# Second attention pass by once-fetched tiles and SyncE copies; fewer lone tiles in the convolutions

### What is the reference?

```python
edge_index = stack([src, dst])
x = layernorm(x + L0(edge_index, x))             # additive attention, summed by dst
x = layernorm(x + L1(x, edge_index, edge_attr))  # query/key/value attention, 4 heads
x = layernorm(x + L2(x, edge_index))             # edge MLP, summed by src
x = layernorm(x + L3(x, edge_index, weight))     # two graph convolutions

def L1(x, ...):
    Q, K, V = x @ Wq, x @ Wk, x @ Wv
    attn = leaky(sum(Q[dst] * K[src], -1) * SCALE + edge_attr @ We)
    w = exp(attn - max(attn)); w = w / segment_sum(w, dst)[dst]
    agg = segment_sum(V[src] * w, dst) @ Wo + bo
    return relu(concat([x, agg]) @ Wm + bm)

def gcn_layer(x, row, col, ew, W, b):            # twice in L3
    h = x @ W
    return segment_sum(h[row] * (dis[row] * ew * dis[col])[:, None], col) + b
```

### Which lines change?

The second attention pass fetches 784 tiles (782 and padding) once each into 16 slots; SyncE copies the slot that a step needs into the ring of 16 step rows, 128 KB each time, by the table that the first pass uses. GpSimd waits before it overwrites a slot until the steps that use it are copied (`free_dram`), and counts landed tiles by pairs. The columns of source numbers by step (`src_i`) and ScalarE's index copies fall away; the rings have moved within the arena. In the convolutions every 97th tile (8 of 782) is fetched row by row, all 128 rows by SyncE.

```diff
-RUN = 48
+RUN = 96
 SPAN = RUN + 1
 LONE = ET // SPAN
+KV_SLOTS = 16
+KV_GROUPS = KV_SLOTS // G
...
             def _(pool):                                  # second attention pass
...
-                edge_rounds(pool, lambda i, g, past, left: gather(pool, i, g, past, t1, 2 * D, l1_placed))
+                def half_landed(h):
+                    j, second = h // 2, h % 2
+                    before = 16 * TILES // RING if second else 0
+                    pool.wait_ge((tile_in if second else gathered)[j % RING], before + 32 * (j // RING + 1))
+                    pool.sem_inc(l1_landed, 1)
+                for t in range(TILES):
+                    j = t // G
+                    if t % G == 0 and j >= KV_GROUPS:
+                        n = j - KV_GROUPS
+                        if n % ROW_REGS == 0:
+                            end = min(n + ROW_REGS, FREE_FROM)
+                            pool.reg_load(loaded[0:end - n], kv_free[:, n:end])
+                        pool.reg_alu(bounded, loaded[n % ROW_REGS], 0, ALU.max)
+                        pool.wait_ge(l1_copied, pool.snap(bounded, min_val=0, max_val=GROUPS - 1) + 1)
+                        pool.sem_inc(rounds, 1)
+                    if t % 2 and t >= 5:
+                        half_landed((t - 5) // 2)
+                    at = (t + ONCE_FROM) % KV_SLOTS * 2 * D
+                    q_.indirect_dma_start(kv_slots[:, at:at + 2 * D], None, t1, bass.IndirectOffsetOnAxis(
+                        ap=src_t[:, t:t + 1].bitcast(U32), axis=0)).then_inc((tile_in if t % G >= 2 else gathered)[j % RING], 16)
+                for h in range((TILES - 1 - 5) // 2 + 1, TILES // 2):
+                    half_landed(h)

             def _(sp):
...
+                def copies(m, later_rows=True):
+                    begun = not isinstance(m, int) or m > 0
+                    sp.reg_load(regs, kv_tile[0:1, bass.ds(m * RING * G, RING * G)])
+                    for g in range(RING):
+                        if g % 2 == 0 and (begun or g) and (g == 0 or later_rows):
+                            sp.wait_ge(l1_hotT, m * RING + g)
+                            sp.sem_inc(rounds, 1)
+                            rows(m * RING + g + 2, 1 - g // 2)
+                        if begun:
+                            sp.wait_ge(l1_wide, m * RING + g - RING + 1)
+                            sp.sem_inc(rounds, 1)
+                        if g:
+                            sp.wait_ge(l1_rows[g - 1], m * (16 * G) + 16 * G)
+                            sp.sem_inc(l1_copied, 1)
+                        elif begun:
+                            sp.wait_ge(l1_rows[RING - 1], m * (16 * G))
+                            sp.sem_inc(l1_copied, 1)
+                        sp.reg_alu(first, regs[g * G + G - 1], 1, ALU.logical_shift_right)
+                        sp.reg_alu(bounded, first, ONCE_FROM // 2, ALU.max)
+                        sp.wait_ge(l1_landed, sp.snap(bounded, ...) - (ONCE_FROM // 2 - 1))
+                        sp.sem_inc(rounds, 1)
+                        for u in range(G):
+                            sp.reg_alu(slot_reg, regs[g * G + u], KV_SLOTS - 1, ALU.bitwise_and)
+                            slot = sp.snap(slot_reg, min_val=0, max_val=KV_SLOTS - 1)
+                            sp.dma_start(kv_rows[:, g * G + u, :], kv_slots[:, bass.ds(slot * (2 * D), 2 * D)]).then_inc(l1_rows[g], 16)
...
             def step(i, g, past, left):                   # VectorE
-                    arrived(dve, i, g)
+                    dve.wait_ge(l1_rows[g], 16 * G * (i + 1))
...
+                    dve.wait_ge(l1_placed, k + 1)
                     ch(v.tensor_add(lg[:, g, 0, :], lg[:, g, 0, :], bias_now[:, g, :]))
...
                 def _(sp):                                # convolutions
-                        for p in range(SP_ROWS):
+                        lone = CSLOTS + n % LONE_SLOTS
+                        for p in range(P):
                             if p % ROW_REGS == 0:
-                                numbers(sp, regs, n, p, min(p + ROW_REGS, SP_ROWS))
-                            fetch(sp, regs, n, p, sp_row_in)
-                        sp.wait_ge(sp_row_in, 16 * SP_ROWS * (n + 1))
-                        sp.sem_inc(sp_tile_in, 1)
+                                sp.reg_load(regs, lone_src[0:1, n * P + p:n * P + p + ROW_REGS])
+                            row = sp.snap(regs[p % ROW_REGS], min_val=0, max_val=NP - 1)
+                            sp.dma_start(conv_ring[p:p + 1, lone * D:(lone + 1) * D], table[bass.ds(row, 1), :]).then_inc(row_in, 16)
+                        sp.wait_ge(row_in, 16 * P * (n + 1))
+                        sp.sem_inc(lone_in, 1)
```

More of the change, by code:

```diff
@@ L51 @@
 LONE_SLOTS = 12
-SP_ROWS, ROW_REGS = 64, 16
+ROW_REGS = 16
 RTILE_GROUPS = -(-(ET - LONE) // CG)
@@ L80 @@
 ONCE_GROUPS = ONCE // G
+TILES = TILE_GROUPS * G
+KV_SLOTS = 16
+KV_GROUPS = KV_SLOTS // G
 LOOKUP_AT = 188
@@ L160, in build @@
         step_tile_dram = nc.dram_tensor("step_tile_dram", [COLS], I32, kind="Internal").ap()
+        free_dram = nc.dram_tensor("free_dram", [TILE_GROUPS], I32, kind="Internal").ap()
         step_node_dram = nc.dram_tensor("step_node_dram", [COLS], I32, kind="Internal").ap()
@@ L167, in build @@
         tab = sb("tab", [P, NT, AW])
-        arena = sb("arena", [P, NT * 3 * D // 2 + RING * G * 2 * D])
+        ARENA = NT * 3 * D // 2 + RING * G * 2 * D
+        arena = sb("arena", [P, ARENA + COLS])
         look = arena[:, 0:NT * D].rearrange("p (t c) -> p t c", t=NT)
-        hotT_f = arena[:, NT * D:NT * D + RING * G * P].rearrange("p (a e) -> p a e", a=RING)
+        kv_slots = arena[:, NT * D:NT * D + KV_SLOTS * 2 * D]
+        kv_rows = arena[:, ARENA + COLS - RING * G * 2 * D:ARENA + COLS].rearrange("p (s d) -> p s d", s=RING * G)
+        assert NT * D + KV_SLOTS * 2 * D <= ARENA + COLS - RING * G * 2 * D
         ring = arena[:, NT * 3 * D // 2:NT * 3 * D // 2 + RING * G * 2 * D].rearrange("p (s d) -> p s d", s=RING * G)
@@ L184, in build @@
         neg_max = sb("neg_max", [P, NT + G - 1])
-        src_i = sb("src_i", [P, COLS], I32)
+        tile_numbers = arena[0:1, ARENA:ARENA + ET].bitcast(I32)
         rel = sb("rel", [P, COLS])
@@ L195, in build @@
         bias_now = sb("bias_now", [P, RING, G * H])
-        hot = sb("hot", [P, RING, G, P], BF16)
+        hots = sb("hots", [P, 2 * RING * G * P], BF16)
+        hot = hots[:, 0:RING * G * P].rearrange("p (a b c) -> p a b c", a=RING, b=G)
         hotf = sb("hotf", [P, RING, G, P])
-        hotT = sb("hotT", [P, RING, G * P], BF16)
+        hotT = hots[:, RING * G * P:2 * RING * G * P].rearrange("p (a e) -> p a e", a=RING)
+        hotT_f = hots.bitcast(F32)[:, :].rearrange("p (a e) -> p a e", a=RING)
         wide = sb("wide", [P, RING, G, AW])
@@ L316, in build @@
         rs_row = rs[0:1, :, :].rearrange("p a b -> p (a b)").bitcast(I32)
-        FREE_FROM = TILE_GROUPS - ONCE_GROUPS
+        FREE_FROM = TILE_GROUPS - KV_GROUPS
         EARLY_STEPS = (3 * D + 2 * AW) // (RING * G) * RING * G
@@ L321, in build @@
         assert FREE_FROM + STEPS - EARLY_STEPS <= NT * 2 * H
+        kv_tables = tabf[0:1, COLS * H:COLS * H + STEPS + FREE_FROM].bitcast(I32)
+        kv_tile, kv_free = kv_tables[:, 0:STEPS], kv_tables[:, STEPS:STEPS + FREE_FROM]
+        assert COLS * H + STEPS + FREE_FROM <= NT * 3 * EH // 2
         walk_i = sb("walk_i", [P, SB], I32)
@@ L330, in build @@
         slots_out = sem("slots_out", False)
-        gcount = [0]
         v, s_, t_, q_ = nc.vector, nc.scalar, nc.tensor, nc.gpsimd
@@ L343, in build @@
         node_out, steps_got, keys_done, tiles_done = sem("node_out"), sem("steps_got"), sem("keys_done"), sem("tiles_done")
-        src_ready, rows_ready, keys_made = sem("src_ready"), sem("rows_ready"), sem("keys_made")
-        (src_T, src_kept, rel_T, rel_kept, ew_T, ew_kept, attr_T, attr_kept) = (
-            sem(f"rows_{n}") for n in ("src_T", "src_kept", "rel_T", "rel_kept", "ew_T", "ew_kept", "attr_T", "attr_kept"))
+        rows_ready, keys_made = sem("rows_ready"), sem("keys_made")
+        (rel_T, rel_kept, ew_T, ew_kept, attr_T, attr_kept) = (
+            sem(f"rows_{n}") for n in ("rel_T", "rel_kept", "ew_T", "ew_kept", "attr_T", "attr_kept"))
         w_T, w0_cleared, node_in = sem("w_T"), sem("w0_cleared"), sem("node_in")
@@ L418, in _ @@
                 q_.iota(part_i[:, :], pattern=[[P, SB]], base=0, channel_multiplier=1).then_inc(iota_made, 1)
-                q_.iota(src_i[0:1, 0:ET], pattern=[[1, ET]], base=0, channel_multiplier=0).then_inc(iota_made, 1)
+                q_.iota(tile_numbers, pattern=[[1, ET]], base=0, channel_multiplier=0).then_inc(iota_made, 1)
                 q_.memset(ident[:, :], 0.0).then_inc(iota_made, 1)
@@ L470, in _ @@
                 ch(v.memset(one_row[:, :], 1.0))
-                ch(v.tensor_copy(kv_row[:, :], src_i[0:1, 0:ET]))
+                ch(v.tensor_copy(kv_row[:, :], tile_numbers))
                 dve.wait_ge(loaded_dst, 16)
```

(62 more changed lines are left out.)

### Where does the old version spend its time?

One profiled execution on the slowest core, in us unless ns is written; L12 is line 12 of the kernel. 1 busy time (PEld: TensorE's weight loads), 2 busy tenths in 40 slices (PEclk: granted clock), 3 DMA queues, 4 the chain that ended last, 5 costly groups with the idle time before them and its releaser, 6 DMA issues. The chain is left out here.

```text
span 5495.6 us, 96477 instructions
## 1 busy us (share of the span) xinstructions
PE 3147.9 (57%) x16921; PEld 2733.5 (50%) x16922; DVE 3263.1 (59%) x11448; ACT 1478.3 (27%) x5423; POOL 3847.6 (70%) x3973
## 2 busy tenths in 40 slices
PE   4444444466666666678888988444444454444443
PEld 3333343355555555567777777333333343333343
DVE  5887788676787888754444444544444444444446
ACT  2333334345555555442212222300000010000001
POOL 4777777626777777547777775377777757777775
PEclk7555555577887888775555555765555575556555
DMA  6344344424444444311111211111111121111112
GB/s 146 101 107 105 105 107 108 95 71 132 130 131 132 132 130 132 90 50 53 53 53 53 56 53 31 51 55 55 55 54 53 53 64 56 55 55 54 53 53 66
DMA packets 350110, 437.83 MB, mean 80 GB/s; under 512 B 102302, under 2 KB 251644, under 8 KB 349841
## 3 DMA queue, kind: packets, MB, share of 16 engines
q0 software_dynamic: 140384, 291.05, 19.7%
q1 hardware_dynamic: 193952, 137.60, 8.5%
q10 hardware_dynamic: 15504, 6.54, 0.5%
HBM read 352.91 MB, written 26.57 MB: 69 GB/s over the span
## 5 line engine op out<-in xcount | busy, mean ns | idle before, releaser
L2471 POOL DMA_INDIRECT arena<-table_gcn,idx_now x1536 | 1457.4, 949 | 610.2 <-issue 414.1
L2572 PE MATMUL pair<-arena,hotf 128*128 x3328 | 754.7, 418 | 1092.3 <-POOLq L2041 1028.7
L2572 PEld LDWEIGHTS pair<-arena,hotf 128*128 128x128 f32 x3328 | 704.5, 321 | 1135.0 <-issue 1135.0
L2593 DVE TENSOR_SCALAR hotf<-iota,rel_now,ew_now 128x128 f32<-128x128 f32 x1664 | 444.9, 367 | 952.7 <-PE pair L2575 861.9
L378 POOL DMA_INDIRECT arena<-table_attention,src_t x784 | 797.4, 1017 | 285.2 <-issue 234.2
L768 POOL DMA_INDIRECT arena<-table_key_value,idx_now x832 | 790.1, 950 | 276.3 <-issue 220.9
L2076 POOL DMA_INDIRECT arena<-table_edge_mlp,idx_now x784 | 760.8, 970 | 260.6 <-issue 212.1
L1283 PE MATMUL pair<-wide,hotf 128*128 128x130 f32 x1664 | 431.5, 440 | 617.4 <-ACT wide L1196 609.0
L1283 PEld LDWEIGHTS pair<-wide,hotf 128*128 128x128 f32 x1664 | 369.6, 326 | 681.3 <-ACT wide L1196 671.8
L2506 ACT COPY idx_now<-src_t 128x8 int32<-128x8 int32 x192 | 35.9, 197 | 1566.7 <-PE pair L2575 1176.8
L1618 PE MATMUL pair<-wide,hotf 128*128 128x132 f32 x1664 | 312.7, 346 | 235.5 <-DVE acc L1648 235.5
(11 more groups left out here) (378 smaller groups left out, 5603.4 us busy)
## 6 DMA issues: line engine op xcount, KB each, us to landing
arena<-arena SPq DMA_DIRECT2D x832, 65.0 KB
arena<-table_gcn SPq DMA_DIRECT2D x1920, 0.5 KB
arena<-table_gcn ACTq DMA_DIRECT2D x1920, 0.5 KB
key<-rel_dram SPq DMA_DIRECT2D x104, 256.0 KB, 3.5
arena<-rel_dram SPq DMA_DIRECT2D x52, 512.0 KB, 3.7
arena<-table_gcn,idx_now POOLq DMA_INDIRECT x1536, 2.5
arena<-table_key_value,idx_now POOLq DMA_INDIRECT x832, 2.9
arena<-table_attention,src_t POOLq DMA_INDIRECT x784
```

Of the source, the lines that this page charges most:

```text
L2471: q_.indirect_dma_start(conv_ring[:, slot * D:(slot + 1) * D], None, table, bass.IndirectOffsetOnAxis(ap=idx_now[:, slot:slot + 1].bitcast ...
L2572: t_.matmul(sums[:, bass.ds(offset * D, D)], hot8[:, g % 2, u, :], conv_ring[:, bass.ds(slot * D, D)], start=False, stop=False)
L2593: last = v.tensor_scalar(out=hot8[:, g % 2, u, :], in0=iota[:, :], scalar1=rel_now[:, at], scalar2=ew_now[:, at], op0=ALU.is_equal, op1=AL ...
```

### How long did it take before?

| | before |
|---|---|
| time, median of 3 | 5495.95 us |
| profiled execution: time, span | 5497.43 us, 5495.6 us |
| GpSimd busy | 3847.6 us (70%) |
| VectorE busy | 3263.1 us (59%) |
| TensorE busy (matmul) | 3147.9 us (57%) |
| ScalarE busy | 1478.3 us (27%) |
| gathers of the second attention pass | 832, 790.1 us busy, 276.3 us idle before them |
| gathers of both convolutions | 1536, 1457.4 us busy, 610.2 us idle before them |

### What was expected?

The prediction took GpSimd's gathers, one every 1.25 us, to set the pace in the second attention pass and the convolutions. Its terms, -60 + 20 + 16 + 4 - 2 = -22 us, gave 5473 us, range 5446 to 5515.

### Did it help?

Change in run time: +3.7%.

| | before | after |
|---|---|---|
| time, median of 8 | 5494.9 us | 5697.2 us |
| ratio, 95% interval | | 1.0368, 1.0356 to 1.0379 |
| span of the profiled execution | 5495.6 us | 5700.8 us |
| second attention pass, first to last gather | 1252.1 to 2293.8: 1041.7 us | 1254.9 to 2477.9: 1223.0 us |
| last gather there to the first of the edge MLP | 105.0 us | 117.3 us |

The kernel is 3.7% slower, about 202 us. Of the 205.2 us between the two spans the second attention pass has 181.3 us, its end 12.3 us and the convolutions 15.5 us. The other stretches together give back 3.9 us.

The account below looks back on a forecast made before the run.

Parts of the forecast that it names:

- The step that failed: Taken from the first attention pass: a copy holds SyncE's queue 0.51 us, four 2 us of about 4.8; SyncE keeps up.
- Forty-eight fewer gathers, -60 us: Second attention pass: 832 - 784 = 48 gathers fall away, at 1.25 us each 60 us off the path.
- Slower gathers beside copies, +16 us: Second attention pass: gathers beside the new copies estimated at 1.27 us each, costing 784 x 0.02 = 16 us.
- The convolutions, +20 us: Both convolutions: 1552 gathers for 1536, 16 x 1.25 = 20 us more; ScalarE's dropped row fetches don't set the pace.
- The ends of the pass, +4 us: Second attention pass: one more hop at start and end, at about 2.9 us for a gather to land, adds 4 us.
- the setup, -2 us: At the start: the dropped turning of the source numbers saves 2 us, an estimate.
- The way to the other side: Second attention pass: larger copies and 16-tile ring hold gathers at 1.36 us, kernel near 5542 us; slower by over 0.2%: chance 0.17.

### Why was the prediction wrong?

**The main cause.** In the second attention pass SyncE waits until the copies of one step group have landed before it issues the next group's four. Four copies take 2.7 us to issue and the wait and signals 3.1 us more, so a group takes 5.8 to 5.9 us; before the change GpSimd's gathers allowed 1041.7 / 208 = 5.0 us. The 208 groups stretch the pass by 181 us. A kernel that issues first and waits afterwards, with nothing else altered, took the pass from 1223.0 to 1060.9 us and the kernel from 3.68% above the kernel before to 0.91%. The bytes of a copy add to the cost of that order: with the order kept and 64 KB in each copy for 128 KB (the values left out) the pass took 1129.6 us and the kernel, timed once, 5605.69 us.

**The step that failed.** I argued that a copy holds SyncE's queue for 0.51 us, four of them 2 us of the 4.8 us of a step group, so SyncE keeps up. That counts issue time only, and puts the wait for landing at nothing. In the trace the starts lie 0.73 to 0.75 us apart, and, far more important, the new code puts a landing into every cycle, which so takes 5.9 us for 4.8. The first attention pass, which I took as proof that this scheme works, has its wait behind the copies; I compared the copies and not the place of the wait. The diff showed it.

**Forty-eight fewer gathers, -60 us.** The gathers did go, but they are worth 1.25 us each only while GpSimd sets the pace. With SyncE as the pace setter the 784 gathers took 1223.0 / 784 = 1.56 us each. Even with the wait moved behind the copies the pass was 19 us longer than before. With the values left out of gathers and copies and 32 slots as well it was 1012.2 us, 29.5 us shorter than before, the most of this gain that any run showed.

**Slower gathers beside copies, +16 us.** The sign was right and the size too small. With the wait moved the pass took 1060.9 us, 81 us above 784 x 1.25 = 980 us. About 20 us of that are longer gathers (975 ns in the mean for 950 ns), and GpSimd's 32 waits for a free slot show 34.1 us, 24 us more than 32 times its usual 0.30 us. Halving the rows of gathers and copies took off 35 us, doubling the 16 slots then 13 us.

**The convolutions, +20 us.** Right: the convolutions' part alone, put into the kernel before, made it 0.37% slower, 18 to 20 us, and 16 gathers more at 1.25 us are 20 us; in the trace of the changed kernel both took 15.5 us longer.

**The ends of the pass, +4 us, and the setup, -2 us.** Both too favourable. From the last gather to the first of the edge MLP 12.3 us were added; with the wait moved behind the copies it was 5.4 us, so more than half of it belongs to that order as well. No row stood behind the 2 us of setup, and no run showed them: the second pass began 2.8 us later rather than earlier, and the first gather of the first pass already at 77.3 us for 68.1. In the other four runs with the new second pass that first gather started at 74.3 to 79.8 us, in those with the old one at 68.1 to 71.0. I did not track down why.

**The way to the other side.** I named copies of twice the size and a ring of only 16 slots, at 1.36 us a gather and 5542 us. Both count, but they are the small part: with them alone, after the wait was moved, the pass took 1060.9 / 784 = 1.35 us a gather and the kernel 5534.7 us, 49 us above the kernel before where I had named 46. That closeness is partly luck, since I took the rate over from another stage. What lifts the 1.35 us to the 1.56 us of the changed kernel is the order of the wait.

### What carries over to other kernels?

When an engine copies for others, count its cycle from first issue to next first issue, and ask whether a wait for its own transfers lies inside it: issue time plus landing is the cycle then, and the bytes of a copy count too. Issue the next batch first and wait for the last one afterwards, as long as its buffers allow it. A scheme taken over from another stage must be compared line by line in its waits; the same order cost 24 us by the trace and 39 us by the time (one run) in the first attention pass, where the copies had 65 KB and the gathers set nearly the same pace, and about 150 to 165 us in the second, where they had 128 KB.

### What did the runs show of the hardware that was not expected?

With the wait still ahead of the copies, 64 KB less in each of SyncE's four copies shortened its serial cycle by 0.45 us (5.92 to 5.47 us), although the DMA engines were only busy 0.66 of the time.

GpSimd's gathers took 946 ns in the median in the second pass before and after the change, but their mean rose from 950 to 978 ns beside SyncE's copies: 10 of 832 were longer than 1 us before, 94 of 784 after. Over all runs the mean was 947 to 957 ns in the three without these copies and 962 to 978 ns in the five with them, and rows of 512 B took as long as rows of 1 KB (977 and 978 ns). But the copies aren't shown to be the cause: in the edge MLP, where SyncE issues no such copies, the mean lay between 954 and 970 ns over the runs, and in the first pass, beside copies of 65 KB, between 1006 and 1017 ns. What stretches them was not tried.
